# Attention without row tiles: values transposed from key tiles, residual added by DMA, two weight pieces moved to the feed-forward stage

### What is the reference?

```python
qkv = src.reshape(B, S, H, 64).transpose(0, 2, 1, 3)         # q = k = v = src
attn = _sliding_attn(qkv, qkv, qkv, 256)                      # 256 keys to each side
x = _layernorm(src + attn, ln1_g, ln1_b)                      # residual: src
ff = jnp.maximum(x @ W1 + b1, 0.0) @ W2 + b2                  # 1024 -> 4096 -> 1024
x1 = _layernorm(src + _layernorm(x + ff, ln2_g, ln2_b))
out = _layernorm(x1 + moe(x1))                                # 8 experts, top 2
```

### What was edited?

Attention no longer loads rows. TensorE transposes each key tile (already loaded) back to tokens on partitions, VectorE copies the result into `VTOK`; GpSimd writes only the column of ones. The attention output goes to a buffer `YT` and from there to `y_d` without the residual. When a row of `y_d` is loaded into `U` for the first layer norm, GpSimd issues a DMA that adds the row of the source to it (`pool_residual`). The product with the values comes three units after the scores instead of two; key tiles have nine buffers instead of seven. Of the 16 weight pieces, 12 are loaded in attention and four after it.

```diff
+    def pe_first_values(self, m):
+        te, kt = self.te, FIRST[m]          # FIRST = (2, 0, 1, 3, 4, 5)
+        te.wait_ge(self.c_k[kt % NK], 16)
+        if m >= 2:
+            te.wait_ge(self.s_vt, m - 1)
+        for dc in range(DC):
+            mm = te.matmul(self.PSB[:, 6 + m % 2, 128 * dc:128 * dc + 128], self.SRCB[:, kt % NK, dc, :], self.IDENT,
+                           is_transpose=True, start=True, stop=True)
+        mm.then_inc(self.s_tv, 1)
...
-        for n in range(NU + 2):
+        for n in range(2, NU + 3):
...
+                if hp % 2 == 0:
+                    if i or q >= 2:
+                        te.wait_ge(self.s_ev, 4 * i + q - 1)
+                    else:
+                        te.wait_ge(self.s_vt, len(FIRST) - 1 + q)
+                    if kt < NKT:
+                        if q == 0:
+                            te.wait_ge(self.c_k[kt % NK], 16 * (kt // NK + 1))
+                        for x in range(2):
+                            te.matmul(self.PSB[:, bank, 768 + 128 * x:896 + 128 * x], self.SRCB[:, kt % NK, 2 * q + x, :],
+                                      self.IDENT, is_transpose=True, start=True, stop=True)
...
-                y = self.SF[:, (i + 2) % 6, 64 * h0:64 * (h0 + nh)]
-                add = ve.tensor_add(y, y, self.TMP[:, k, 0:64 * nh])
...
+                    copy = ve.tensor_copy(self.VTOK[:, kt % NV, 4 * q:4 * q + 4, 0:64],
+                                          self.PSB[:, bank, 768:1024].rearrange("p (h d) -> p h d", d=64))
...
+                mul = ve.tensor_mul(self.YT[:, i % NY, 256 * q:256 * q + 256].rearrange("p (h c) -> p h c", c=64), acc[:, :, 0:64],
+                                    self.RD[k].unsqueeze(2).broadcast_to([128, 4, 64]))
...
-    def pool_value(self, kt):
...
+    def pool_residual(self, t):
+
+        ge = self.ge
+        ge.wait_ge(self.c_u[t % 4], 16 * (t // 4 + 1))
+        ge.dma_start(out=self.U[t % 4], in_=self.d_srcP[HALO + 128 * t:HALO + 128 * t + 128, :],
+                     accum_op=ALU.add).then_inc(self.c_us[t % 4], 16)
...
-            if i < 12:
+            if i < 11:
                 self.pool_weights(i)
-            elif i >= 14:
-                self.pool_weights(i - 2)
+            elif i == 11:
+                ge.wait_ge(self.s_qk, 8 * i)
+                self.pool_weights(i)
+            if i in (5, 6):
+                self.pool_residual(i - 5)
...
-    def sp_rows(self, kt):
-        self.sy.dma_start(out=self.SF[:, kt % 6], in_=self.d_srcP[128 * kt:128 * kt + 128, :]).then_inc(self.c_sf[kt % 6], 16)
...
     def pool_ffn(self):
         ge = self.ge
         ge.wait_ge(self.s_pv, NU)
-        ge.wait_ge(self.s_y, NT)
-        self.pool_weights(14)
-        self.pool_weights(15)
+        for i in range(12, 16):
+            self.pool_weights(i)
         ge.wait_ge(self.c_g2, 32)
         self.pool_sb(0)
         self.pool_sb(1)
+        self.pool_residual(2)
+        self.pool_residual(3)
         piece = 0
...
                 self.pool_precast(piece)
                 piece += 1
                 self.pool_scatter(pa)
+            if more and b:
+                self.pool_residual(na)
             if more:
                 self.pool_rstd(na % 2, na, self.s_va1, self.s_rs1)
+            if more and b:
+                self.pool_residual(nb)
             if b:
                 self.pool_scatter(pb)
```

More of the change, by code:

```diff
@@ L31 @@
 LN_EPS = 1e-5
+NK, NV, NY = 9, 8, 3
+FIRST = (2, 0, 1, 3, 4, 5)
 CAP = 640
@@ L173, in sbuf @@
         self.RS = [con(f"rs{k}_s", [128, 1], F32) for k in range(4)]
-        self.RD = [con(f"rd{k}_s", [128, 6], F32) for k in range(2)]
+        self.RD = [con(f"rd{k}_s", [128, 4], F32) for k in range(2)]
         g = self.G = {}
@@ L209, in sbuf @@
         a = Bump(RA, SBUF_END)
[L210 to L217, removed]
+        self.SRCB = at("srcb", [128, NK, DC, 128], BF16, a.take(NK * 2048))
+        self.VTOK = at("vtok", [128, NV, H, 65], BF16, a.take(NV * 2080))
+        self.YT = at("yt", [128, NY, D], F32, a.take(NY * 4096))
+        self.ES = at("es", [128, 4, 1280], BF16, a.take(4 * 2560))
+        self.ONESF = at("onesf_s", [1, 128], F32, a.take(512))
+        self.IDENTF = at("identf_s", [128, 128], F32, a.take(512))
         b = Bump(RA, SBUF_END)
@@ L260, in sems @@
         sem = self.nc.alloc_semaphore
-        self.s_peek, self.s_qk0, self.s_qk, self.s_pv = sem("s_peek"), sem("s_qk0"), sem("s_qk"), sem("s_pv")
+        self.s_peek, self.s_tv, self.s_qk0, self.s_qk, self.s_pv = sem("s_peek"), sem("s_tv"), sem("s_qk0"), sem("s_qk"), sem("s_pv")
         self.s_t8, self.s_f1, self.s_f2q, self.s_f2 = sem("s_t8"), sem("s_f1"), sem("s_f2q"), sem("s_f2")
@@ L270, in sems @@
         self.s_idf, self.s_mrow, self.s_negm, self.s_mk = sem("s_idf"), sem("s_mrow"), sem("s_negm"), sem("s_mk")
-        self.s_ev, self.s_y, self.s_u1 = sem("s_ev"), sem("s_y"), sem("s_u1")
+        self.s_ev, self.s_u1, self.s_vt = sem("s_ev"), sem("s_u1"), sem("s_vt")
         self.s_va1, self.s_va2, self.s_va3, self.s_va4 = sem("s_va1"), sem("s_va2"), sem("s_va3"), sem("s_va4")
@@ L276, in sems @@
         self.v, self.vd = Order(self.nc, "s_v"), Order(self.nc, "f_v")
-        self.s_vt, self.s_sb, self.s_ga0 = sem("s_vt"), sem("s_sb"), sem("s_ga0")
+        self.s_vo, self.s_sb, self.s_ga0 = sem("s_vo"), sem("s_sb"), sem("s_ga0")
         self.s_rs1, self.s_rs2, self.s_rs3, self.s_rs4 = sem("s_rs1"), sem("s_rs2"), sem("s_rs3"), sem("s_rs4")
@@ L282, in sems @@
             sem("c_id"), sem("c_att"), sem("c_gate"), sem("c_g1"), sem("c_g2"), sem("c_b2"))
-        self.c_k = [sem(f"c_k{k}") for k in range(7)]
-        self.c_sf = [sem(f"c_sf{k}") for k in range(6)]
-        self.c_ys = [sem(f"c_ys{k}") for k in range(3)]
+        self.c_k = [sem(f"c_k{k}") for k in range(NK)]
+        self.c_ys = [sem(f"c_ys{k}") for k in range(NY)]
         self.c_w1, self.c_w2 = sem("c_w1"), sem("c_w2")
         self.c_u = [sem(f"c_u{k}") for k in range(4)]
+        self.c_us = [sem(f"c_us{k}") for k in range(4)]
         self.c_sb = [sem(f"c_sb{k}") for k in range(2)]
@@ L303, in sems, with pe_scores @@
         self.f_y, self.f_acc, self.f_va, self.f_rs, self.f_fo = sem("f_y"), sem("f_acc"), sem("f_va"), sem("f_rs"), sem("f_fo")
+    def pe_scores(self, n):
+        te = self.te
+        i, hp = divmod(n, 8)
+        b0 = 3 * (n % 2)
+        if hp == 0:
+            for kt in range(0 if i == 0 else i + 4, i + 5):
+                te.wait_ge(self.c_k[kt % NK], 16 * (kt // NK + 1))
+        if n >= 2:
+            te.wait_ge(self.s_ex, n - 1)
+        for m, (j, hf) in enumerate(((4, 0), (1, 1), (0, 0), (2, 1), (1, 0), (3, 1), (2, 0), (4, 1), (3, 0), (0, 1))):
+            col = 896 * hf + 128 * j
+            if m == 9:
+                te.wait_ge(self.s_qk0, n + 1)
+            mm = te.matmul(self.PS[:, b0 + col // 512, col % 512:col % 512 + 128],
+                           self.SRCB[64 * hf:64 * hf + 64, (i + j) % NK, hp, :],
+                           self.SRCB[64 * hf:64 * hf + 64, (i + 2) % NK, hp, :],
+                           start=True, stop=True)
+            if m == 0:
+                mm.then_inc(self.s_qk0, 1)
+            if m == 9:
+                mm.then_inc(self.s_qk, 1)
+    def pe_first_values(self, m):
[7 more added lines that the diff above has]
+        mm.then_inc(self.s_tv, 1)
     def pe_attention(self):
@@ L310, in pe_attention @@
             te.wait_ge(self.c_k[k], 16)
-        te.matmul(PS[:, 0, :], self.SRCB[0:64, 2, 0, :], self.SRCB[0:64, 0:4, 0, :],
+        te.matmul(PS[:, 3, :], self.SRCB[0:64, 2, 0, :], self.SRCB[0:64, 0:4, 0, :],
                   start=True, stop=True).then_inc(self.s_peek, 1)
+        self.pe_scores(0)
         te.wait_ge(self.s_idf, 1)
         te.wait_ge(self.s_mrow, 1)
-        te.matmul(PS[0:1, 1, 0:128], self.MROW, self.IDENTF, is_transpose=True,
+        te.matmul(PS[0:1, 4, 0:128], self.MROW, self.IDENTF, is_transpose=True,
@@ L316, in pe_attention @@
                   start=True, stop=True).then_inc(self.s_peek, 1)
         te.wait_ge(self.s_mrow, 2)
-        te.matmul(PS[:, 1, 0:1], self.ONESF, self.MROW[0:1, :], start=True, stop=True).then_inc(self.s_peek, 1)
+        te.matmul(PS[:, 4, 0:1], self.ONESF, self.MROW[0:1, :], start=True, stop=True).then_inc(self.s_peek, 1)
+        self.pe_first_values(0)
+        self.pe_first_values(1)
         te.wait_ge(self.s_negm, 1)
-        for n in range(NU + 2):
+        self.pe_scores(1)
+        for m in range(2, len(FIRST)):
+            self.pe_first_values(m)
@@ L342, in pe_attention @@
-            if n >= 2:
-                p = n - 2
+                self.pe_scores(n)
+            if n >= 3:
+                p = n - 3
                 i, hp = divmod(p, 8)
-                g = 3 * i + hp // 3
-                bank = 6 + g % 2
+                q, kt = hp // 2, i + 6
+                bank = 6 + q % 2
                 if hp == 0:
                     te.wait_ge(self.s_vt, i + 5)
```

(101 more changed lines are left out.)

### What does the profiler show before the change?

The page is one execution under the profiler, slowest core; times in us unless marked ns, Lnnn a source line. Parts: engine busy times, 40 slices in busy tenths (PEclk is TensorE's granted clock), DMA queues, the critical chain, the costliest instruction groups (busy, mean ns, idle before and its releaser), DMA issues.

```text
span 1308.0 us, 25521 instructions; the slowest of 8 cores (1277.5 to 1308.0 us)
## 1 busy us (share of the span) xinstructions
PE 1094.9 (84%) x9348; PEld 724.4 (55%) x9348; DVE 602.7 (46%) x1309; ACT 447.2 (34%) x584; POOL 355.1 (27%) x374
## 2 busy tenths in 40 slices
PE   3777775999999999999999502999798979997996
PEld 2565554756565656565656201756465646655563
DVE  1555566445555555555552610162525333451525
ACT  3888895525252525252423100121111211121210
POOL 3111221222232323232322113041515242433324
PEclk9878786999999999999999855999999989998998
DMA  9998987969494949495947598073988399838521
GB/s 212 174 208 189 179 204 151 309 207 163 107 149 110 156 106 159 101 151 123 166 97 148 76 306 284 1 254 118 171 210 241 111 169 262 276 64 210 136 103 64
DMA packets 71639, 216.69 MB, mean 166 GB/s; under 512 B 14291, under 2 KB 14419, under 8 KB 69206
## 3 DMA queue, kind: packets, MB, share of 16 engines
q0 software_dynamic: 44960, 114.86, 48.3%
q1 hardware_dynamic: 21414, 88.97, 21.7%
q10 hardware_dynamic: 5136, 11.14, 2.4%
HBM read 237.86 MB, written 110.23 MB: 266 GB/s over the span
## 4 chain that ended last, share of the span: by engine, by line
PE 51%; DMA 18%; DVE 13%; issue 7%; POOL 5%; ACT 5%; DVEq 1%; SPq 0%; another core or an unknown queue 0%; POOLq 0%; ACTq 0%
PE ps L595 12%; PE ps L620 12%; PE ps L1034 10%; PE ps L1027 8%; DMA out<-os,xgs 6%; PE ps L1045 4%; DMA y_d<-sf 4%; ACT es L377 3%; POOL rs_s L451 2%; DMA srcb<-srcTB 2%; DVE st_s L383 2%; DMA xg_d<-hi,si_s 2%; DVE ga L1112 2%; DVE st_s L384 2%; DMA sb<-srcP 2%
## 5 line engine op out<-in xcount | busy, mean ns | idle before, releaser
L595 PE MATMUL ps<-ut,w_s 128*128 128x256 bf16 x2048 | 243.0, 275 | 19.4 <-ACT hq L692 16.2
L620 PE MATMUL ps<-w_s,hq 128*128 128x512 bf16 x1024 | 226.4, 379 | 0.0
L595 PEld LDWEIGHTS ps<-ut,w_s 128*128 128x128 bf16 x2048 | 190.4, 98 | 59.8 <-issue 30.9
L451 POOL TENSOR_TENSOR rs_s<-vee_s,mh_s 128x1 f32<-128x1 f32 x88 | 82.2, 934 | 431.4 <-DVE vee_s L386 427.7
L377 ACT ACTIVATE es<-ps,negm_s 128x1280 bf16<-128x1280 f32 x128 | 162.4, 1328 | 50.4 <-PE ps L334 50.1
L1034 PE MATMUL ps<-xt,w1e 128*128 128x320 bf16 x1024 | 156.8, 307 | 27.3 <-DVE ab L1101 25.3
L620 PEld LDWEIGHTS ps<-w_s,hq 128*128 128x128 bf16 x1024 | 98.2, 98 | 120.1 <-issue 6.8
L1027 PE MATMUL ps<-xt,w1e 128*128 128x320 bf16 x1024 | 152.7, 303 | 13.6 <-ACT xt L1058 8.2
L692 ACT ACTIVATE hq<-ps,b1t_s 128x256 bf16<-128x256 f32 x256 | 120.1, 474 | 120.9 <-PE ps L595 120.0
L1045 PE MATMUL ps<-w2e,ab 128*128 128x512 bf16 x640 | 144.0, 379 | 0.0
L1034 PEld LDWEIGHTS ps<-xt,w1e 128*128 128x128 bf16 x1024 | 102.2, 100 | 71.8 <-issue 29.7
(11 more groups left out here) (113 smaller groups left out, 997.5 us busy)
## 6 DMA issues: line engine op xcount, KB each, us to landing
pw_d<-mw POOLq DMA_DIRECT2D x15, 2048.0 KB, 19.8
w1e<-pw_d SPq DMA_DIRECT2D x5, 4096.0 KB, 39.2
w_s<-w POOLq DMA_DIRECT2D x16, 1024.0 KB, 14.9
w1e<-mw POOLq DMA_DIRECT2D x12, 1024.0 KB
xg_d<-hi ACTq DMA_DIRECT2D x1, 10880.0 KB, 53.6
xgs<-xg_d SPq DMA_DIRECT2D x8, 1360.0 KB, 12.0
sf<-srcP SPq DMA_DIRECT2D x20, 512.0 KB, 11.8
w2e<-pw_d SPq DMA_DIRECT2D x5, 2048.0 KB, 51.0
```

Of the source, the lines that this page charges most:

```text
L451: self.ge.tensor_tensor(self.RS[k], self.VE[k], self.MH, ALU.pow).then_inc(done, 1)
L595: mm = te.matmul(PS[:, n % 2, 0:256], self.W1[:, dc, 128 * hc:128 * hc + 128], self.UT[:, dc, :], start=(dc == 0), stop=(dc == DC - 1))
L620: mm = te.matmul(PS[:, 4 + 2 * k + hf, :], self.HQ[:, hc, 128 * k:128 * k + 128], self.W2[:, hc, 512 * hf:512 * hf + 512], start=False, st ...
```

### How fast was the old version?

| | before |
|---|---|
| median of 3 runs (lowest to highest) | 1307.56 us (1302.87 to 1315.59) |
| the profiled execution: time / span of the slowest core | 1309.6 / 1308.0 us |
| attention ends (first cast of the next stage starts) | 218.6 us |
| busy share of the span: PE, DVE, ACT, POOL | 84%, 46%, 34%, 27% |
| mean granted TensorE clock of the core, share of full speed | 0.924 |
| the same, 150 to 200 us / 250 to 300 us | 0.75 / 1.00 |
| DMA engines busy, 65 to 100 us / 150 to 200 us | 1.00 / 0.93 |

### What was predicted before the run?

ScalarE's exp was taken as attention's floor, with DMA engines some 90% busy. From 1307.6 us: minus 14 for attention, plus 18 for block 0, plus 78 for blocks 1 to 6, giving 1390 us, between 1325 and 1435.

### Did it help?

The edit cost 10.0% of the run time.

The change makes the kernel slower: 1473.49 us as the median of four runs (1432.69 to 1509.14), against 1306.46 us for the kernel before on the same chip (1302.87 to 1315.59). In two of the four, 1503 and 1509 us, one die ran at a lower granted clock (0.79 and 0.85 in place of 0.90); ratios leave such runs out, here and in the experiments, and here the ratio to the kernel before is 1.0996 with a 95% interval of 1.0876 to 1.1116 (runs of 1432.69 and 1443.55 us). The profiled run's slowest core is core 7 with a span of 1431.0 us; before, it was core 3 with 1308.0, and core 7 took 1289.8.

What follows compares the result with a forecast made beforehand.

Steps and rivals of the forecast that it cites:

- took back 14 us: Attention: removing 10.5 MB of row loads and two weight pieces recovers 14 of ScalarE's idle 50 us.
- +18 us: Block 0: a wait of about 15 us for late weight pieces, with the residual of tiles 2 and 3 behind them.
- about 55 us: After attention: four queued weight pieces at 14.9 us each, with the expert buffer's fill beside them, take about 55 us in all.
- Blocks 1 to 6: Feed-forward blocks: residual adds issued by GpSimd after precast and scatters cost 13 us per block, 78 in six.
- one that shares the engines: Blocks 1 to 6: the add shares the engines with the precast, lands in 5 us; both waits come to 7 us.
- The first case: Blocks 1 to 6: the add waits its turn behind the precast; TensorE waits some 14 us, second tile some 3 more.
- The compromise between the cases: Blocks 1 to 6: 13 us per block taken, given cases of 14 plus 3 us and of 7 us.
- The strongest way to the other side: Adds land within 3 us, weights in time, attention 30 us less: about 1290 us; chance of faster by over 1% 0.10.

### Why the direction was right and the size wrong

**The main cause.** The feed-forward stage now needs, per block, two DMAs that add the residual to rows already loaded, between that load and the layer norm whose result TensorE transposes. The first of them was issued just after a 2 MB cast of expert weights and landed 18 us after its issue, and TensorE stood still for 16 us per block. On one core the stretch from block 0's second layer to the end of the last block took 597.3 us in place of 459.6. With the adds left out the kernel took 1312.54 us, 0.9999 of the kernel before as it ran beside it on the same chip; with only the weight cast issued behind the adds, 1347.41 us, a ratio of 1.0244 in place of 1.0996.

**Attention.** The forecast took back 14 us, from fewer bytes to load. On one core the stage ended at 201.0 in place of 217.1 us: the size is right. ScalarE's exponentials kept about the same busy time (159.2 us, 162.4 before) and lost 12.9 us of idle time. Which part of the change brought this, the bytes, the deeper buffers or the product one unit later, no run separates.

**Block 0.** The forecast was +18 us for four late weight pieces (about 15) and the adds behind them (3); measured +21.1 us, of which 16.2 us is TensorE's wait for the weights and 2.2 us its wait for an add. That is close, but the two waits lie over one another: with two of the pieces moved back into attention, TensorE waited 10.2 us for the add instead. The prediction's "about 55 us" for the pieces is not four times 14.9 us, which would be 60; from the end of attention to the end of the wait it was 53.9 us. Without the adds, moving the two pieces back took the ratio from 0.9999 to 0.981, so the late pieces alone ate attention's gain.

**Blocks 1 to 6: the term that failed.** The forecast weighed two cases, an add that waits for the weight cast to land (14 us for the first tile and 3 for the second) and one that shares the engines (7 us for both), and took 13 us per block, 78 in all. The first case happened: 11 to 22 us of waiting per block, 95.8 us in six. The compromise between the cases was the smaller error, 16 us once the 1.7 us of the kernel before are taken off. The larger one, 43 us, was to price the wait alone and put what comes with it at nothing. On core 7 this stretch grew by 137.7 us: 94.1 us of waits for casts, 26.1 us more busy time of the same matmuls (471.2 in place of 445.1), and 17.0 us more idle time ahead of the first layer's (29.6 for 12.6), with 0.5 us of rest. The added busy time goes with the granted clock, which fell to 0.50 during such a wait and was 0.90 over the whole stretch in place of 1.00: eight transposes took 1.01 us right behind a wait and 0.61 elsewhere. In the added idle time TensorE waited for ScalarE; why ScalarE was later there was not followed up. With the adds left out the granted clock from 300 to 700 us was 0.98 to 1.00 again.

**The reason given for the late add** was only half right. The prediction's first case had it wait its turn behind the weight cast that GpSimd issues before it. It did land about 4 us after that cast, but the shared queue was not needed: with that cast out of the way and a copy of 3 MB in ScalarE's queue instead, the add landed in 22.8 us and the kernel took 1439.32 us again; with neither it landed in 5.4 us. What made it late is a large transfer in flight, from another queue too. Whether that held up the add itself or the scatters just ahead of it in GpSimd's queue stays open.

**The strongest way to the other side** needed adds that land within 3 us and weights in time. With no large transfer beside it an add takes 5.4 us, and GpSimd issues it only after a load of 14.9 us that it waits for earlier in its program. The kernel without adds and with 14 early pieces, 1284.68 us or 0.981 of the kernel before, shows that the gain of attention was there to be had, though it leaves the residual of 14 tiles out.

The sum of 1390 us thus fell short mainly by 52 to 60 us in the blocks (130.5 us between the slowest cores, 137.7 us on core 7, against 78). The range ended at 1435 us; the lowest two of the four runs took 1432.69 and 1443.55, the median of all was 1473.49. That the lowest run lies inside is luck, since the sum had the price of a wait wrong.

### What carries over to other kernels?

A load that feeds the critical path and has slack loses it when a second transfer is put behind it in series: count every transfer, and what else will be in flight at that moment, from any queue. Here a small transfer beside a large one landed with the large one or 3 to 4 us behind it, so that is the landing time to reckon with. Issue what is needed soonest ahead of bulk traffic that nothing waits for. Price a wait of TensorE with the slower matmuls behind it, which here added a quarter to it (26.1 us of busy time to 95.8 us of waits).

### What was not expected of the hardware?

A transfer issued first does not keep its lead: a plain row load of 512 KB, issued 3.6 us before a copy of 3 MB in another queue, took 28.0 us, and the same load without the copy 13 us at most. Adding to a buffer by DMA is not slow by itself: with no large transfer beside it, 512 KB landed in 5.4 us while the DMA engines were about 80% busy, its own traffic included, and the median of twelve such adds was 5.8 us.

How the engines share their time between the copy and the add, so that the add comes last, was not tried.
